# Scores and attention values in two row tiles of 64 partitions over two PSUM banks, masked copies of half the size

## The chip, the cores and the metric

The kernel runs on one core of a Trainium2 chip. The metric is the device time of one execution in microseconds; the kernel before takes 351.6 us (median of 3 runs, 351.21 to 352.28). PE is the matrix engine (TensorE), PEld its weight loads, DVE the vector engine, ACT the scalar engine, POOL is GpSimd, SP is the engine that issues most DMAs.

## The reference, cut to what matters

The input is 128 images of 3 x 64 x 64. Each becomes 16 tokens of 256 channels (2048 tokens in all). Then come a gated convolution over an image's 16 tokens, a low-rank feed-forward part, an attention layer and a feed-forward part with ternary weights. All is float32 but for the last part. The change touches the attention. `x` there is the layer-normed stream, B = 128 images, T = 16 tokens, H = 16 heads of D = 16 channels:

```python
q, k, v = split(x @ W_attn + b_attn, 3)          # to_heads: B, H, T, D
s = einsum('bhtd,bhsd->bhts', q, k)
s = s - s.mean(axis=-1, keepdims=True)
mad = abs(s).mean(axis=-1, keepdims=True) + 1e-06
s = where(causal, s / mad * score_gain, -1000.0)
r = maximum(s, 0.0) ** 4
att = r / (r.sum(axis=-1, keepdims=True) + 1e-06)
y = einsum('bhts,bhsd->bhtd', att, v)            # back to B, T, C
return y @ W_proj + b_proj
```

A score exists only between tokens of one image and within one head, so each true product is 16 x 16 x 16.

## The kernel before

The 2048 tokens go through in 8 chunks of 256 (16 images, two token tiles `t` of 128; the 256 channels are two channel tiles `ct` of 128). Every engine runs a list of steps written out by hand, `PE_TEXT`, `ACT_TEXT`, `DVE_TEXT`, `POOL_TEXT` and `SP_TEXT` (lines 51 to 115); `scores.3` is step `scores` of chunk 3. In `PE_TEXT` the digits behind a colon are the PSUM banks (of eight, 512 float32 each) that the step writes; `bank_free` (line 570) waits until the last user of each has been read. An engine takes its steps strictly in the order of its list, so a step that waits holds all behind it.

The steps of the attention for a chunk, in the order of their data:

- `k`, `q`, `vv` (PE, lines 585 and 577): the three products, with `wqkv_sb`.
- `ke`, `qe` (ACT, lines 496 and 504) take k and q out of PSUM, transposed (channels on the partitions).
- `kpar` (DVE, line 929) takes each image's mean off the keys and writes `k_par`, two buffers, one with the even images (other columns zero), one with the odd. `vpar` (line 943) does the same for the values by even and odd heads.
- `qa` (ACT, line 514) and `qp` (POOL, line 408) write `q_blocks`: for each of the eight heads `g` of a channel tile one copy of q (128 x 512) with all but that head's 16 partitions set to zero by a scale of 0 or 1 from `image_sb`. ACT makes four of the copies, POOL four. Both wait until the scores of the chunk before have been computed, as `q_blocks` is one buffer.
- `scores` (PE, line 700): 32 matrix products. Each has 32 columns of `k_par` as weights (two images, of which one is zero) over all 128 partitions, and 128 moving columns of `q_blocks` (8 heads x 16 tokens of one image); the second (`e` = 1) accumulates onto the first. The four `j` write the four groups of 32 PSUM partitions, each of them a column tile of the array. All go to one bank.
- `sabs` (ACT, line 522) reads the scores as absolute values, `mask` (DVE, line 955) reads them again, one instruction of 128x512, and frees the bank. `sqa`, `sqb` square twice.
- `sumsa`, `sumsb` (PE), `den` (DVE), `spread` (PE), `smul` (DVE): the sums, their inverse, and the division.
- `aa` (ACT, line 536) and `ap` (POOL, line 418) write `att_blocks`, eight masked copies by image, as `qa` and `qp` do.
- `av` (PE, line 738): 32 products like those of `scores`, weights from `v_par`, moving columns from `att_blocks`, into one bank. `yt` (ACT, line 544) takes it out, `proj` (PE, line 753) projects it, `addproj` (DVE) adds.

A float32 product shows in the trace as two PE rows, each with a weight load of its own: `scores` and `av` have 64 pairs per chunk each.

Around it: `patch`/`patchb` (line 628), `v`, `u`, `wo` are the first two layers, `conva` to `convd` (DVE, line 909) the convolution, `ffa`/`ffb` (line 666) a product in two row tiles of 64 partitions over two banks, `g0` to `g3`, `m0` to `m3`, `qmax`, `qn0`/`qn1`, `t4a`/`t4b`, `da`/`db`, `fin` the last layer. The input chunks go through four buffers `xT`, of which two are the memory of `gated` (line 270). The raw ternary weights are loaded into `q_blocks` and `att_blocks` (line 272), which the attention needs only later; `wabs` (ACT), `wsum` (PE), `wmean`, `tb` (DVE) and `tern` (ACT) make ternary weights of them.

Of the kernel before, what the change touches and what calls it, by code (L numbers as in the profile page):

```python
# [12 lines left out]
P = 128  # L13
# [15 lines left out]
HPC = P // HD  # L29
CONV = ("conva", "convb", "convc", "convd")  # L30
# [3 lines left out]
BY_PART = {"b_qk": 2 * CT, "decay": CT, "gain": 1, "image_of": IPT, "causal": SEQ, "identity": P, "b1": FF}  # L34
# [17 lines left out]
    patch.0:0 tturn0.0:1 patchb.0 tmm0.0 patch.1:2 patch.2:3 turn0.0:4 tturn1.0 patchb.1 tmm1.0 v.0:5 u.0:6  # L52
    patchb.2 tturn2.0 turn0.1:7 wsum.0:0 patch.3:4 tmm2.0 u.1:2 tturn3.0 v.1:5 tmm3.0 turn0.2:6 patchb.3 u.2:7
    v.2:3 patch.4:0 patch.5:2 patchb.4 patchb.5 patch.6:1 wo.0:6 wo.1:5 patchb.6 patch.7:3 turn1.0:7 patchb.7
    u1.0:4 turn0.3:6 turn1.1:5 ffa.0:67 u1.1:4 u.3:5 v.3:0 ffb.0:67 u2.0:4 wo.2:5 turn0.4:0 u2b.0 ffa.1:67
    v2.0:0 ffb.1:45 u2.1:6 u.4:7 u2b.1 turn1.2:4 v.4:5 v2.1:0 turn2.0:7 u1.2:6 wo.3:4 k.0:5 ffa.2:67 q.0:0
    turn2.1:5 vv.0:4 ffb.2:67 k.1:0 u2.2:5 scores.0:4 u2b.2 sumsa.0:6 v2.2:7 q.1:0 sumsb.0 vv.1:5 turn1.3:4
    spread.0:7 turn2.2:0 wo.4:6 scores.1:5 k.2:4 av.0:7 q.2:0 proj.0:6 sumsa.1:5 vv.2:4 sumsb.1 scores.2:7
    turn1.4:0 u1.3:6 sumsa.2:4 turn3.0:0 u1.4:6 spread.1:5 g0.0:06 g1.0:75 sumsb.2 spread.2:0 g2.0:46 av.1:0
    g3.0:74 ffa.3:56 proj.1:0 av.2:7 ffb.3:45 proj.2:6 u2.3:7 t4a.0:0 u2b.3 ffa.4:45 t4b.0:6 v2.3:0 da.0:7  # L60
    ffb.4:45 turn3.1:6 db.0 u2.4:0 u2b.4 g0.1:45 turn3.2:6 v2.4:0 turn2.3:7 g1.1:42 k.3:6 g2.1:75 turn0.5:4
    g3.1:02 q.3:6 v.5:7 vv.3:4 u.5:0 t4a.1:5 g0.2:26 t4b.1:7 da.1:4 turn2.4:0 scores.3:5 db.1 sumsa.3:2 g1.2:76
    k.4:0 g2.2:54 q.4:7 sumsb.3 g3.2:01 vv.4:5 wo.5:4 spread.3:7 turn0.6:6 scores.4:0 v.6:2 sumsa.4:6 u.6:4
    av.3:1 turn1.5:7 proj.3:2 t4a.2:4 u1.5:1 da.2:7 t4b.2:4 db.2 ffa.5:01 sumsb.4 wo.6:4 ffb.5:01 u2.5:7
# [1040 lines left out]
```

## Time and profile before

| what | value |
|---|---|
| median of 3 runs | 351.6 us |
| profiled execution, its own time | 351.17 us |
| its span, first to last instruction | 349.4 us |
| granted clock of PE, mean | 0.985 |
| PE / PEld / DVE / ACT / POOL busy | 316.8 / 245.2 / 289.7 / 205.6 / 112.2 us |

The span is 1.8 us shorter than the profiled execution's time; the rest lies around it. PE's busy time counts each matrix product until its modelled end, so a PE that starts too few products can still look busy: the distance between the starts in the timeline tells more. The row views used below are the page (its slices are of 8.7 us), sums by window, the timeline by engine, groups by line, and the waits.

### The profile page before, as it was taken

To read this page: it belongs to the slowest core of one execution; us is meant where nothing else is said; L and a number is where in the kernel's file an instruction comes from. 1 tells how busy PE (TensorE), PEld (TensorE's weight loads), DVE (VectorE), ACT (ScalarE), POOL (GpSimd) and SP (SyncE) were. 2 spreads that over 40 slices of the span, in tenths; PEclk is the share of its full clock that TensorE was granted. 3 is DMA by queue.
4 is the path that set the end of the run, shared out by engine and by line. 5 is a ranking of instruction groups with operands and counts; after the bars stand their busy time and mean duration, and the time that the engine had idled before them with its cause. 6 is when DMAs were issued, how large, how long until landed. Compare 5 with 4: busy or idle time off the path is not lost. (4 is left out here: it accounts for less than half of the span.)

```text
span 349.4 us, 7727 instructions
## 1 busy us (share of the span) xinstructions
PE 316.8 (91%) x2846; PEld 245.2 (70%) x2846; DVE 289.7 (83%) x818; ACT 205.6 (59%) x338; POOL 112.2 (32%) x165
## 2 busy tenths in 40 slices
PE   7899999999998999789899989797999999998735
PEld 5787888777776787467577767566776778676324
DVE  4435899999999747549799999899999859988993
ACT  4067703186484864686666644647748968693523
POOL 5211002533352842233341243026444442361100
PEclk9999999999999999899999999999999999999978
DMA  8999200000000000000000000000000000000001
GB/s 286 428 412 369 92 2 0 0 4 2 0 0 4 2 2 2 0 2 3 31 2 2 30 3 2 30 2 1 3 2 0 2 2 3 5 28 32 30 3 60
DMA packets 5461, 16.43 MB, mean 47 GB/s; under 512 B 512, under 2 KB 2736, under 8 KB 5040
## 3 DMA queue, kind: packets, MB, share of 16 engines
q1 hardware_dynamic: 5200, 15.80, 11.6%
q8 instruction: 23, 0.38, 0.5%
q10 hardware_dynamic: 224, 0.15, 0.1%
q14 instruction: 14, 0.11, 0.1%
HBM read 13.84 MB, written 2.10 MB: 46 GB/s over the span
## 5 line engine op out<-in xcount | busy, mean ns | idle before, releaser
L923 DVE SCALAR_TENSOR_TENSOR o<-v,taps,o 128x192 f32<-128x192 f32 (+14 forms) x240 | 71.0, 365 | 0.0
L397 POOL TENSOR_SCALAR ve<-mv 128x2 f32<-128x2 f32 x32 | 8.6, 269 | 136.1 <-DVE mv L821 135.9
L406 POOL TENSOR_TENSOR h<-h,by_row_sb 128x512 f32<-128x512 f32 x16 | 26.1, 1631 | 22.6 <-DVE z L829 22.6
L424 POOL TENSOR_SCALAR att_blocks<-att,by_part_sb 128x512 f32<-128x512 f32 x32 | 22.5, 721 | 28.7 <-issue 18.5
L589 PE MATMUL banks<-zT,attn_sb 128*128 128x256 f32 x128 | 31.2, 387 | 0.0
L829 DVE TENSOR_SCALAR z<-h,mv,rstd 128x256 f32<-128x256 f32 x64 | 27.1, 464 | 4.7 <-POOL rstd L400 4.1
L589 PE MATMUL banks<-zT,mixer_sb 128*128 128x256 f32 x128 | 30.6, 385 | 0.0
L415 POOL TENSOR_SCALAR q_blocks<-qT,by_part_sb 128x512 f32<-128x512 f32 x32 | 24.7, 791 | 15.9 <-ACT qT L511 15.7
L436 ACT ACTIVATE zT<-banks 128x512 f32<-128x512 f32 x24 | 14.4, 600 | 24.0 <-PE banks L647 23.5
L489 ACT ACTIVATE hid<-banks,by_part_sb 128x256 f32<-128x256 f32 x64 | 25.2, 483 | 5.2 <-PE banks L673 5.1
L589 PEld LDWEIGHTS banks<-zT,attn_sb 128*128 128x128 f32 x128 | 23.5, 190 | 4.5 <-issue 0.8
L589 PEld LDWEIGHTS banks<-zT,mixer_sb 128*128 128x128 f32 x128 | 23.6, 190 | 4.1 <-issue 1.1
L1010 DVE TENSOR_TENSOR gated<-gated,banks 128x512 f32<-128x512 f32 x32 | 20.9, 679 | 6.3 <-ACT gated L559 5.7
L559 ACT ACTIVATE gated<-banks,qs 128x512 f32<-128x512 f32 x32 | 21.7, 685 | 7.2 <-PE banks L774 7.2
L436 ACT ACTIVATE gated_qT<-banks 128x1024 bf16<-128x1024 f16 x16 | 16.1, 1024 | 16.8 <-PE banks L784 16.8
L818 DVE BATCH_NORM_STATS2 stats<-h 128x6 f32<-128x256 f32 x64 | 24.1, 418 | 1.1
L637 PE MATMUL banks<-wp_sb,xT 128*128 128x256 f32 x96 | 22.5, 386 | 2.4 <-DMA xT<-in_x 2.3
L400 POOL TENSOR_TENSOR rstd<-ve,half_pow 128x2 f32<-128x2 f32 x32 | 23.3, 728 | 2.7
L542 ACT ACTIVATE att_blocks<-att,by_part_sb 128x512 f32<-128x512 f32 x32 | 20.5, 718 | 3.3 <-PE banks L748 2.9
L814 DVE TENSOR_TENSOR h<-banks,h 128x512 f32<-128x512 f32 x24 | 16.4, 682 | 7.3 <-PE banks L581 7.2
L774 PE MATMUL banks<-wg_q,xqT 128*128 128x512 bf16 x64 | 19.5, 386 | 3.1 <-issue 1.6
L637 PE MATMUL banks<-wp_sb,gated 128*128 128x256 f32 x96 | 21.9, 380 | 0.0
(152 smaller groups left out, 716.6 us busy)
## 6 DMA issues: line engine op xcount, KB each, us to landing
gated<-in_x SPq DMA_DIRECT2D x4, 768.0 KB, 7.9
xT<-in_x SPq DMA_DIRECT2D x3, 768.0 KB, 8.5
q_blocks<-in_w_gate_up SPq DMA_DIRECT2D x1, 2048.0 KB, 14.5
out<-h SPq DMA_DIRECT2D x8, 256.0 KB, 2.1
att_blocks<-in_w_down SPq DMA_DIRECT2D x1, 1024.0 KB, 16.5
attn_sb<-in_attn SPq DMA_DIRECT2D x1, 1024.0 KB, 10.6
wp_sb<-in_w_patch SPq DMA_DIRECT2D x3, 256.0 KB, 3.7
xT<-in_x SPq DMA_DIRECT2D x3, 256.0 KB, 4.3
```

The source lines that it names most:

```text
L400: pool.tensor_tensor(rstd[g][:, :], ve[g][:, :], half_pow[:, :], ALU.pow).then_inc(rstd_ready[n], 1)
L406: pool.tensor_tensor(h[g][:, :, :], h[g][:, :, :], bias[:, None, :].to_broadcast([P, TT, HID]), ALU.add).then_inc(biased[n], 1)
L415: ins = pool.tensor_scalar(q_blocks[:, :, g, :], qT[b][:, :, :], image_sb[:, g:g + 1], 1.0, ALU.mult, ALU.mult)
L424: ins = pool.tensor_scalar(att_blocks[:, :, g, :], att[b][:, :, :], image_sb[:, g:g + 1], 1.0, ALU.mult, ALU.mult)
L436: act.activation(dst, src, func, **how).then_inc(banks.out_of(op, c), 1)
L489: act.activation(hid[:, f, :].rearrange("p (t s) -> p t s", t=TT), banks.both(src, c)[:, :, n * P:(n + 1) * P], ACT.Gelu_apprx_tanh, bias= ...
L559: act.activation(gated[b][:, t, n * HALF:(n + 1) * HALF], banks.at(GATE[i], c, 0), ACT.Silu, scale=qs[b][:, 2, t:t + 1]).then_inc(banks.ou ...
L589: ins = pe.matmul(banks.at(op, c)[:, n * CHUNK:(n + 1) * CHUNK], weights[:, ct, first + n * P:first + (n + 1) * P], src[:, ct, :], start=( ...
L637: ins = pe.matmul(banks.at("patch", c)[:, t * HID:(t + 1) * HID], xT[c % XT_BUFS][:, k, tok(t)], wp_sb[:, k, :], start=(k == 0), stop=(k = ...
L818: link(vec.bn_stats(stats[g][:, t, :], h[g][:, t, :]))
L829: return [vec.tensor_scalar(slot[:, t, :], h[g][:, t, :], mv[g][:, t, 0:1], rstd[g][:, t:t + 1], ALU.subtract, ALU.mult) for t in range(TT)]
L923: link(vec.scalar_tensor_tensor(dst[:, :, lag:], src[:, :, 0:SEQ - lag], tap, dst[:, :, lag:], ALU.mult, ALU.add))
```

## The change

- `scores` and `av` are cut in two row tiles (`HALVES` = 2): partitions 0 to 63 and 64 to 127. Each holds four of a tile's eight heads (or images), so that a product has 64 partitions and `GROUP * SEQ` = 64 moving columns in place of 128 and 128. There are 64 products in each step in place of 32. The halves write two banks, 256 columns of each.
- `q_blocks` and `att_blocks` have four copies in place of eight: `half_sb` marks the partition's group within its half, one copy holds head g on partitions 0 to 63 and head g + 4 on 64 to 127. ACT and POOL make two of each in place of four. `att_blocks` is laid out flat.
- `mask` is two instructions of 128x256, one from each bank. `sabs` and `yt` read both banks in one instruction. A bank pair is freed by one count on the first of the two.
- All four `xT` have memory of their own. The raw gate weights go to `q_blocks`, the raw up weights to `gated[0]` (two DMAs with a semaphore each, in place of one), the raw down weights to `att_blocks`; the scratch of `wabs` is `gated[1]`.
- All five lists are in a new order, and the banks are given anew.

```diff
+GROUP = HPC // 2
+HALVES = 2
...
 PE_TEXT = """
...
-    v2.0:0 ffb.1:45 u2.1:6 u.4:7 u2b.1 turn1.2:4 v.4:5 v2.1:0 turn2.0:7 u1.2:6 wo.3:4 k.0:5 ffa.2:67 q.0:0
-    turn2.1:5 vv.0:4 ffb.2:67 k.1:0 u2.2:5 scores.0:4 u2b.2 sumsa.0:6 v2.2:7 q.1:0 sumsb.0 vv.1:5 turn1.3:4
+    u2.1:7 wo.2:5 u2b.1 turn2.0:1 turn0.4:3 v2.1:4 k.0:7 v.4:1 q.0:5 turn1.2:3 turn2.1:4 vv.0:7 k.1:1
+    scores.0:34 q.1:5 sumsa.0:7 wo.3:1 sumsb.0 scores.1:34 u1.2:5 vv.1:1 spread.0:5 ffa.2:34 turn1.3:7 sumsa.1:1
...
 DVE_TEXT = """
...
-    mask.6 q3.5 qmax.4 kpar.7 m0.5 qn0.4 vpar.7 qn1.4 den.6 m1.5 mask.7 fin.3 smul.6 den.7 m3.5 m2.5 smul.7
+    m0.4 m2.4 smul.6 m1.4 fin.3 kpar.7 m3.4 qmax.4 vpar.7 mask.7 qn0.4 addproj.6 qn1.4 den.7 q3.6 smul.7 m0.5
...
 SP_TEXT = """
-    xload.0 lrest.0 lmix.0 lposb.0 xload.1 xload.2 llow.0 lraw.0 ldown.0 xload.3 xload.4 xload.5 lattn.0 xload.6
-    lv1.0 xload.7 store.0 store.1 store.2 store.3 store.4 store.5 store.6 store.7
+    xload.0 xload.1 lv1.0 lrest.0 lposb.0 lmix.0 lraw.0 llow.0 xload.2 ldown.0 lattn.0 xload.3 xload.4 xload.5
+    xload.6 xload.7 store.0 store.1 store.2 store.3 store.4 store.5 store.6 store.7
...
-        q_blocks = sb("q_blocks", [P, CT, HPC, CHUNK])
-        att_blocks = sb("att_blocks", [P, TT, IPT, HID])
+        q_blocks = sb("q_blocks", [P, CT, GROUP, CHUNK])
+        att_blocks = sb("att_blocks", [P, GROUP, TT * HID])
...
-                    for g in range(HPC // 2, HPC):
-                        ins = pool.tensor_scalar(q_blocks[:, :, g, :], qT[b][:, :, :], image_sb[:, g:g + 1], 1.0,
+                        for r in range(HALVES):
+                            pool.wait_ge(*banks.full("scores", c - 1, r))
+                    for g in range(GROUP // 2, GROUP):
+                        ins = pool.tensor_scalar(q_blocks[:, :, g, :], qT[b][:, :, :], half_sb[:, g:g + 1], 1.0,
...
-                                    ins = pe.matmul(banks.at(op, c)[32 * j:32 * j + 32, t * HID + ct * P:t * HID + (ct + 1) * P],
-                                                    k_par[e][b][:, ct, t * P + 32 * j:t * P + 32 * j + 32],
-                                                    q_blocks[:, ct, :, image * SEQ:(image + 1) * SEQ],
-                                                    start=(e == 0), stop=(e == 1))
-                    ins.then_inc(banks.ready_of(op, c), 1)
+                                    for r in range(HALVES):
+                                        rows = slice(r * P // 2, (r + 1) * P // 2)
+                                        first = (t * CT + ct) * GROUP * SEQ
+                                        ins = pe.matmul(banks.at(op, c, r)[32 * j:32 * j + 32, first:first + GROUP * SEQ],
+                                                        k_par[e][b][rows, ct, t * P + 32 * j:t * P + 32 * j + 32],
+                                                        q_blocks[rows, ct, :, image * SEQ:(image + 1) * SEQ],
+                                                        start=(e == 0), stop=(e == 1))
+                                        if (t, ct, e, j) == (TT - 1, CT - 1, 1, 3):
+                                            ins.then_inc(banks.ready_of(op, c, r), 1)
...
-                    vec.scalar_tensor_tensor(att[b][:, :, :].rearrange("p t (h s) -> p (t h) s", s=SEQ), per_image(banks.at("scores", c)),
-                                             0.0, causal_sb[:, None, :].to_broadcast([P, TT * HEADS, SEQ]), ALU.max, ALU.mult
-                                             ).then_inc(banks.out_of("scores", c), 1)
+                    for r in range(HALVES):
+                        ins = vec.scalar_tensor_tensor(per_image(att[b][:, r, :]), per_image(banks.at("scores", c, r)[:, 0:HID]), 0.0,
+                                                       causal_sb[:, None, :].to_broadcast([P, HID // SEQ, SEQ]), ALU.max, ALU.mult)
+                    ins.then_inc(banks.out_of("scores", c, 0), 1)
```

`av` is cut in the same way as `scores`.

## Rows read from the trace of the kernel before

**Rows 1.** The page: busy time of each engine, then four lines of the 40 slices.
```profile
PE 316.8 (91%) x2846; PEld 245.2 (70%) x2846; DVE 289.7 (83%) x818; ACT 205.6 (59%) x338; POOL 112.2 (32%) x165
...
PE   7899999999998999789899989797999999998735
...
DVE  4435899999999747549799999899999859988993
```

**Rows 2.** Sums by window: length, PE, PEld, DVE, ACT, POOL busy (count), clock, DMA.
```profile
0.00:37.00 37.00, 33.60 (x158) 27.07 (x159) 17.41 (x62) 18.95 (x22) 10.01 (x27) 1.00 0.88 354
37.00:105.00 68.00, 66.89 (x412) 54.68 (x412) 67.08 (x209) 34.12 (x58) 20.49 (x25) 1.00 0.04 13
105.00:150.00 45.00, 40.84 (x506) 31.82 (x506) 30.64 (x86) 28.21 (x51) 18.77 (x28) 0.96 0.01 2
150.00:300.00 150.00, 138.98 (x1360) 105.24 (x1358) 135.11 (x370) 100.50 (x177) 55.12 (x75) 1.00 0.02 7
300.00:320.00 20.00, 18.79 (x298) 15.55 (x299) 17.07 (x39) 12.22 (x19) 6.93 (x11) 1.00 0.08 28
320.00:349.40 29.40, 17.67 (x121) 10.87 (x118) 22.42 (x56) 11.60 (x15) 0.93 (x2) 0.88 0.08 28
```

**Rows 3.** Timeline of PE over one `scores` step (start us, length us, what).
```profile
105.85 0.43 PE L710 MATMUL banks<-q_blocks,keven 128*32 128x128 f32 x8
...
107.41 0.40 PE L710 MATMUL banks<-q_blocks,kodd 128*32 128x128 f32 x8
```

**Rows 4.** Windows of the same step's start, its instructions alone (PE, then PEld).
```profile
105.85:105.88 0.03, 0.02 (x4) 0.02 (x4) 1.00 0.00 0
105.88:105.98 0.10, 0.10 (x4) 0.10 (x8) 1.00 0.00 0
105.98:106.01 0.03, 0.03 (x8) 0.03 (x8) 1.00 0.00 0
```

**Rows 5.** Timeline of PE: a step in two row tiles, then the smallest same-tile pair.
```profile
80.97 1.16 PE L673 MATMUL banks<-low,v_sb 64*128 64x128 f32 x16
...
11.77 0.23 PE L617 MATMUL banks<-rpe_w_sb,rhT 32*16 32x32 f32 x2
```

**Rows 6.** Groups by line (busy us, mean ns): eight-column products, and the smallest ones.
```profile
L726 PE MATMUL banks<-by_part_sb,s_abs 128*128 128x8 f32 x64 | 8.0, 252 | 0.0
...
L617 PE MATMUL banks<-rpe_w_sb,rhT 32*16 32x32 f32 x6 | 0.7, 193 | 0.0
```

**Rows 7.** Groups by line: the masked copies on ACT and POOL.
```profile
L520 ACT ACTIVATE q_blocks<-qT,by_part_sb 128x512 f32<-128x512 f32 x32 | 20.5, 718 | 0.5
L542 ACT ACTIVATE att_blocks<-att,by_part_sb 128x512 f32<-128x512 f32 x32 | 20.5, 718 | 3.3 <-PE banks L748 2.9 <-DVE att L984 0.3
L415 POOL TENSOR_SCALAR q_blocks<-qT,by_part_sb 128x512 f32<-128x512 f32 x32 | 24.7, 791 | 15.9 <-ACT qT L511 15.7
L424 POOL TENSOR_SCALAR att_blocks<-att,by_part_sb 128x512 f32<-128x512 f32 x32 | 22.5, 721 | 28.7 <-issue 18.5 <-PE banks L748 10.1
```

**Rows 8.** Lines 748 and 710, what ended PE's idle time before them (us, times).
```profile
  ACT att_blocks L542: 3.6, 3
...
  POOL q_blocks L415: 0.7, 1
```

**Rows 9.** Groups by line on DVE: the mask, and its nearest kin with 256 columns.
```profile
L961 DVE SCALAR_TENSOR_TENSOR att<-banks,by_part_sb 128x512 f32<-128x512 f32 x8 | 5.5, 684 | 1.1 <-ACT s_abs L526 0.8 <-issue 0.2
L1035 DVE SCALAR_TENSOR_TENSOR h<-banks,qs,h 128x256 f32<-128x256 f32 x16 | 6.9, 472 | 3.1 <-PE banks L793 3.1
L953 DVE TENSOR_TENSOR veven<-banks,by_row_sb 128x256 f32<-128x256 f32 x8 | 3.3, 415 | 2.4 <-PE banks L581 2.4
```

**Rows 10.** Line 774, a wait that ended with a PSUM read by DVE (us, times).
```profile
  DVE h L814: 1.4, 1
```

**Rows 11.** Timeline: the fourth input chunk's product on PE, the first convolution on DVE.
```profile
29.08 2.84 PE L637 MATMUL banks<-wp_sb,gated 128*128 128x256 f32 x12
...
37.07 0.62 DVE L920 TENSOR_SCALAR o<-v,taps 128x256 f32<-128x256 f32 x2
```

More of the change, by code:

```diff
@@ L139, in __init__, with place @@
                     uses[b] += 1
-                    outs[b] += op not in ("ffa", "ffb")
                     last[b] = op, c
+                if op not in ("ffa", "ffb"):
+                    for b in map(int, taken[:1] if op in ("scores", "av") else taken):
+                        outs[b] += 1
     def at(self, op, c, k=0):
         return self.psum[:, self.use[op, c][k][0], :]
+    def place(self, use, bank):
+        return [u[0] for u in self.use[use]].index(bank)
     def both(self, op, c):
@@ L524, in _ @@
                         act.wait_ge(*banks.full("spread", c - 2))
-                    act.wait_ge(*banks.full("scores", c))
-                    act.activation(flat2(s_abs[b][:, :, :]), banks.at("scores", c), ACT.Abs).then_inc(abs_done, 1)
+                    for r in range(HALVES):
+                        act.wait_ge(*banks.full("scores", c, r))
+                    act.activation(s_abs[b][:, :, :], banks.both("scores", c)[:, :, 0:HID], ACT.Abs).then_inc(abs_done, 1)
                 elif op == "sqa":
@@ L539, in _ @@
                     if c:
-                        act.wait_ge(*banks.full("av", c - 1))
-                    for g in range(IPT // 2):
-                        ins = act.activation(att_blocks[:, :, g, :], att[b][:, :, :], ACT.Copy, scale=image_sb[:, g:g + 1])
+                        for r in range(HALVES):
+                            act.wait_ge(*banks.full("av", c - 1, r))
+                    for g in range(GROUP // 2):
+                        ins = act.activation(att_blocks[:, g, :], flat2(att[b][:, :, :]), ACT.Copy, scale=half_sb[:, g:g + 1])
                     ins.then_inc(att_lower, 1)
@@ L574, in bank_free @@
                     elif last:
-                        pe.wait_ge(banks.out[bank], banks.use[last][[u[0] for u in banks.use[last]].index(bank)][2] + 1)
+                        pe.wait_ge(*banks.taken(*last, 0 if last[0] in ("scores", "av") else banks.place(last, bank)))
             def row_tiles(op, c, lhsT, rhs, kt):
@@ L932, in _ @@
                     if c >= 2:
-                        vec.wait_ge(*banks.full("scores", c - 2))
+                        for r in range(HALVES):
+                            vec.wait_ge(*banks.full("scores", c - 2, r))
                     keys = kT[:, :, :].rearrange("p a (b s) -> p (a b) s", s=SEQ)
@@ L946, in _ @@
                     if c >= 2:
[L947 removed]
+                        for r in range(HALVES):
+                            vec.wait_ge(*banks.full("av", c - 2, r))
                     vec.wait_ge(*banks.full("vv", c))
@@ L955, in _ @@
                 elif op == "mask":
-                    vec.wait_ge(*banks.full("scores", c))
+                    for r in range(HALVES):
+                        vec.wait_ge(*banks.full("scores", c, r))
                     vec.wait_ge(abs_done, c + 1)
```

163 lines of the change are left out of this document (86 added, 77 removed).

## Prediction

> **What bounds the kernel now.** I read the page first for the busy shares, then the sums by window for where each engine stands idle, then the timeline of the step that is changed, then the groups by line for prices, and last the waits.
>
> The page has PE at 91% and DVE at 83% of the span, ACT at 59%, POOL at 32% [rows 1]. Neither of the two leaders bounds it alone, so I cut the span where the slices change [rows 2]. From 37 to 105 us DVE works 67.08 of 68 us: that is the convolution, and no `scores` or `av` falls there, since the first starts at 105.85 [rows 3]. From 105 to 320 us, which holds all 16 of them, PE is idle for 4.2 + 11.0 + 1.2 = 16.4 us of 215, and DVE for 14.4 + 14.9 + 2.9 = 32.2 us. After 320 us the last chunks' last layer runs, PE idle 11.7 us, DVE 7.0. So PE is the nearer bound of the middle, with DVE some 16 us behind it; the first 37 us are set by loads and a chain of short steps, the 68 after them by DVE, the last 29 mostly by DVE. What the change takes off PE can count in the middle only.
>
> **The products.** A `scores` step starts a group of 8 pairs (four products) every (107.41 - 105.85) / 7 = 0.223 us [rows 3], so it holds PE for 8 x 0.223 = 1.78 us, a mean of 1.78 / 64 = 28 ns a pair. Is that the columns' time or the pairs' time? Within one step the windows tell: in the first 0.03 us all four column tiles start a product, and in the next 0.10 us none does, though weight loads do; the next four start from 105.98 on [rows 4]. So four pairs can start within 0.03 us, at most 7.5 ns apart, and then the engine waits until the tiles are through their 128 columns, some 0.11 us. The step is bound by columns. Half the columns are 0.055 us a round, and eight pairs at 7.5 ns are 0.06.
>
> Do two row tiles run side by side? `ffa` does that already: 16 pairs with 128-column weights and 128 moving columns take 1.16 us, 73 ns a pair with the tail [rows 5]. The `sums` step, on all 128 rows with weights as wide and only 8 moving columns, takes 8.0 / 64 = 125 ns a pair [rows 6]. So both loads and products overlap between row tiles. Rows and columns split at once, eight tiles, are in no row; I take it that they add up. The closest bound of one tile's own pace is the pair of 32 columns, two of which take 0.23 us at 0.193 for one, so the second starts about 0.04 us after the first [rows 5, 6]; with 32 more columns (at the 0.055 us per 64 above) that is 0.065. So a round of eight is between 0.055 and 0.065 us; I take 0.06. A step has 128 / 8 = 16 rounds: 0.96 us (0.88 to 1.04) in place of 1.78. Saved: 0.82 x 16 steps = 13.1 us of PE (11.8 to 14.4). What it is if the eight don't run so is in the rivals.
>
> How much of 13.1 arrives? PE would be idle for 16.4 us and DVE for 32.2 us of the middle [rows 2]; take 13.1 out of the length and DVE has 19 left. Two engines that hand work to each other through in-order lists don't both reach that; I take three quarters, 9.8 us (bounds: a quarter, 3.3, and the whole).
>
> **The masked copies.** 64 copies are no longer made: on ACT (20.5 + 20.5) / 2 = 20.5 us, on POOL (24.7 + 22.5) / 2 = 23.6 us [rows 7]. Neither engine bounds, so their busy time is worth nothing. What counts is that `q_blocks` and `att_blocks` are whole some 2 x 0.7 = 1.4 us sooner. PE was held by them for 3.6 us in three waits and 0.7 in one [rows 8]; of these 4.3 us I take 2.0, since the rest of the chain (`spread`, `smul`, the projections) is late next. Bounds: 0 and 4.3.
>
> **The mask.** Two of 128x256 in place of one of 0.684 us. The kin are 0.472 (reads PSUM, the same operation) and 0.415 [rows 9]: 0.94 or 0.83, so +0.26 or +0.15 each. I take the same operation: 8 x 0.26 = +2.1 us of DVE; in a stretch where DVE works 182.8 of 215 us [rows 2] that is +1.8 (bounds 0.5 and 2.1). `sabs` and `yt` read as many elements as before, from two banks: 0.
>
> **Two banks in place of one.** `scores` and `av` hold a pair of eight banks from their start until `mask` and `yt`. PE waits behind a bank, and all of its list with it, if the last reader is late. The nearest row is the one wait of PE that ended with a DVE read of PSUM, 1.4 us [rows 10]. The steps are shorter and `sabs` and `mask` follow at once; I take 0, bound +2.8 (two more such waits).
>
> **The start.** The up-front loads stand in another order: 0.5 MB of `v1` and the 1 MB of `attn` now go ahead of `xload.3`, at 354 GB/s in this stretch [rows 2] 4.2 us more. The step that needs it, `patch.3`, ran at 29.08 [rows 11]; in the new list `u.1` and `v.1`, some 3.7 us of PE, run ahead of it, so it is due at about 33, when it has landed. Moving the loads out of SP's waits for `patch` holds nothing else up: no store comes before them. DVE's long run began with the first convolution at 37.07 [rows 11] and hangs on the same short chain. Worth 0, bounds -2 and +2. The input buffers of their own change no wait: there are four before and after. They, and the up weights in `gated[0]`, cost nothing.
>
> **The new order.** `scores.0` and `scores.1` come a few steps earlier in PE's list, ahead of `ffa.2`. In the end DVE has, after `mask.7`, a few more steps than before (`qn0.4`, `qn1.4`) and some fewer (`fin.3`, `smul.6`). I take 0 for both, bounds -4 and +4; that is the least known term.
>
> **The sum.** 351.2 (the profiled execution, 0.4 under the median) - 9.8 - 2.0 + 1.8 + 0 + 0 + 0 = 341.2, and 0.4 for the median: 341.6; I say 341.5.
>
> **Rivals.**
>
> 1. *A pair costs what it costs* (slower). The mean of 28 ns a pair would be the engine's rate for a load and a product, and the burst of four only what a queue had ready. There are 128 pairs a step now: 3.56 us, +1.78 x 16 = +28.5 us on the engine that bounds. 351.2 + 28.5 - 2.0 + 1.8 is 379.5. It turns slower from about 14 ns a pair, where 128 pairs take the old 1.78 us. Against it: the gap of 0.10 us without a start, which a rate of the engine wouldn't leave [rows 4]. For it: no row has so many pairs in a run. 7%. The Trainium skill (TensorE: Matmul & The Clock Gate, "Wait — 56ns, not 53.3ns?") has a floor of about 25 ns between starts however few the columns, which would be this rival; the same page ("Measured speedup vs the span model") has about 4 ns from tile to tile. TensorEngine Tiling, "Instruction Overhead", says not to take a tiling factor from a dimension that is already small, which 64 columns are. The trace's four starts in 0.03 us speak against the floor across tiles.
>
> 2. *The eight tiles don't add up*: the row halves take turns, and the step stays at 1.78 us. 351.2 - 2.0 + 1.8 + 0.4 = 351.4. Against it the pace of `ffa` [rows 5, 6]. 7%.
>
> 3. *DVE takes over*: a quarter of the 13.1 arrives, as bank pairs and DVE's list hold PE elsewhere. 351.2 - 3.3 - 1.0 + 2.1 + 0.4 = 349.4; 346.5 to 350.5 belongs here. For it: DVE's 9s from slice 18 on [rows 1]. 15%.
>
> 4. *PE is the whole bound*: all of it arrives and the copies' 4.3 with it. 351.2 - 13.1 - 4.3 + 0.5 + 0.4 = 334.7; 332 to 337 is here. 15%.
>
> 5. *The order costs more than the steps save*: bank pairs +2.8, order +4, start +2, mask +2.1, and a quarter of the saving, 351.6 + 10.9 - 3.3 = 359.2 at most; above 352.7 in 4%.
>
> **How the numbers follow.** The forecast, 337 to 346.5, has 52%. About 0.3% (1.1 us) is what a measurement of this kernel can tell from no change: same is 350.5 to 352.7. Faster: 0.52 + 0.15 + 0.15 and a little of rival 2, less a little of 3: 0.81. Same: rival 2 for the most part, 0.08. Slower: rivals 1 and 5, 0.11. The range of 8 in 10 goes from 333 (within rival 4) to 351.5 (rivals 3 and 2); left out are rivals 1 and 5 and the low end of 4.
>
> **What the profile after will show.** Right: line of `scores` with 1024 rows of 64*32 and 128x64 or 64x64 columns, a step's first to last start near 0.95 us; PE's busy time some 13 us less, ACT's 20, POOL's 24; DVE about 2 more; DVE's idle time between 105 and 320 down to some 20 us. Wrong: pairs 25 ns apart all through a step (rival 1); steps of 1.7 us (rival 2); new waits of PE on `s_abs`, `att` or `yT` reads (banks); a first convolution much after 37 us; DVE as idle as before with PE idle more (the order). It would also be wrong if the half clock, which PE was granted briefly in two places [rows 2], came more often because PE pauses more.

## The result, and the profile after

| | median | range | runs | ratio to before [95%] |
|---|---|---|---|---|
| before | 351.46 us | 351.21 to 352.28 | 4 | 1 |
| after | 348.05 us | 347.53 to 348.68 | 4 | 0.990 [0.9875, 0.9925] |

The change makes the kernel 3.4 us faster, 1.0%. The prediction had 341.5 us, so the sign was right and the size was not: two thirds of the gain are missing. 348.05 lies above its forecast of 337 to 346.5 and within the wider range of 333 to 351.5. A kernel has now and then an execution at a lower clock that is some per cent longer, and where one fell among a run's own, the median without it is given too. The profiled execution took 347.53 us (span 345.6), against 351.17 (349.4) before.

The page of the kernel after, which answers to [rows 1]: busy times, slices, and the queue that fetches instructions.

```profile
PE 308.3 (89%) x3860; PEld 241.6 (70%) x3870; DVE 284.9 (82%) x826; ACT 188.4 (54%) x308; POOL 95.4 (28%) x133
...
PE   7999999998998998999777999889988999998735
...
q8 instruction: 31, 0.51, 0.6%
```

ACT lost 17.2 us of work and POOL 16.8, where I had 20 and 24. PE lost 8.5 us, not 13, and it has 1014 more matrix products in its rows. The last line is one that I hadn't looked at: 31 packets of instructions, 16 KB each. The page before has 23:

```profile
q8 instruction: 23, 0.38, 0.5%
```

The sums by window, as in [rows 2]:

```profile
37.00:105.00 68.00, 64.81 (x503) 53.69 (x502) 66.96 (x209) 27.19 (x48) 22.79 (x23) 1.00 0.04 13
105.00:150.00 45.00, 41.47 (x763) 32.11 (x764) 36.08 (x105) 29.47 (x54) 14.45 (x21) 1.00 0.01 3
150.00:300.00 150.00, 133.96 (x2030) 104.22 (x2038) 129.13 (x364) 90.49 (x155) 43.76 (x58) 0.99 0.03 9
300.00:320.00 20.00, 18.80 (x334) 13.74 (x314) 18.44 (x51) 12.08 (x18) 3.76 (x6) 1.00 0.05 16
```

Between 105 and 320 us PE is idle for 3.5 + 16.0 + 1.2 = 20.8 us, which was 16.4. DVE is idle for 31.4, which was 32.2. So PE was given less to do and stands still for longer, and DVE did not take over. What holds PE? The groups by line, with the wait before each at the end:

```profile
L729 PE MATMUL banks<-q_blocks,keven 64*32 64x64 f32 x512 | 11.6, 227 | 2.3 <-issue 1.3 <-DVE kodd L965 0.6 <-ACT q_blocks L530 0.4
L729 PE MATMUL banks<-q_blocks,kodd 64*32 64x64 f32 x512 | 11.5, 223 | 4.0 <-issue 4.0
L771 PE MATMUL banks<-att_blocks,veven 64*32 64x64 f32 x512 | 10.8, 227 | 0.4 <-POOL att_blocks L433 0.4
L771 PE MATMUL banks<-att_blocks,vodd 64*32 64x64 f32 x512 | 10.8, 224 | 0.0
```

The shapes are as forecast, 64 rows by 32 columns of weights and 64 moving columns, and the waits for the copies have shrunk: for all copies PE waited 4.3 us in [rows 8], and waits 1.7 now (0.9 and 0.4 in front of `av`, 0.4 in front of `scores`). But the second group of `scores` has 4.0 us in front of it that end with "issue", which is to say with nothing that the profile shows, and `kodd` is never the first of a step. The time is lost in the middle of steps. The timeline of PE over one `scores` step, its first row, the rows around the stop and the step behind it:

```profile
176.76 0.34 PE L729 MATMUL banks<-q_blocks,keven 64*32 64x64 f32 x16
...
177.59 0.33 PE L729 MATMUL banks<-q_blocks,kodd 64*32 64x64 f32 x10
179.55 0.24 PE L729 MATMUL banks<-q_blocks,kodd 64*32 64x64 f32 x1 [1.64 <-issue]
...
179.75 0.34 PE L729 MATMUL banks<-q_blocks,kodd 64*32 64x64 f32 x9
180.02 1.05 PE L817 MATMUL banks<-wd_q,gated_qT 128*128 128x256 bf16 x8
```

The first 94 pairs start within 0.94 us, the next one 1.86 us after its forerunner. In 11 of the 16 steps there is no such stop, and first to last start is 1.26 to 1.27 us: 10 ns a pair, against 1.68 us before. Five steps, all of them `scores`, stop once: for 1.86, 1.35, 1.73, 1.05 and 0.38 us, 6.4 us together. So the steps gave up 16 x 0.42 = 6.7 us, and the stops took 6.4 of it back.

Where they are is regular. Counting every instruction of PE in the trace from the start (the products, the weight loads and those that only wait for or set semaphores), all five fall at 187 to 191 modulo 256; without the semaphore instructions they would be at 54, 16, 245, 215 and 190. And 256 instructions are what one more packet stands for: 2038 more products and loads on the page, 8 more packets. The DMA view of 176.0 to 178.5 us has one packet, and the trace has it begin at 176.675 us, just ahead of the step:

```profile
q8 instruction: 1, 0.02, 3.3%
```

3.3% of 16 engines for 2.5 us is 1.3 us for the packet. The stop ends 2.9 us after the packet began; the other four end 2.4, 2.8, 2.7 and 2.2 us after theirs. So my theory after the first look was: **PE's instructions come in blocks of 256, the fetch of a block starts after PE has entered the one before and takes 2.2 to 2.9 us, and a step that is itself 256 instructions long runs through its block in 1.3 us and stands.** By the same count PE had been in the block for 3.6 us when the packet of the stop above began, and for 0.6 to 1.9 us in the other four; what sets this delay no run shows. Before, the step is 128 instructions (and a few for semaphores) in 1.78 us, and none of the 16 steps stops.

### The profile page after: what moved, and what is told of

Its sections match the earlier page's. It is cut to its first block and busy times, and to the rows that moved or that the text cites. A ratio compares the mean times of both kernels' runs of the same rounds, so it can differ in the third digit from the quotient of the medians.

```text
span 345.6 us, 9741 instructions
## 1 busy us (share of the span) xinstructions
PE 308.3 (89%) x3860; PEld 241.6 (70%) x3870; DVE 284.9 (82%) x826; ACT 188.4 (54%) x308; POOL 95.4 (28%) x133
## 3 DMA queue, kind: packets, MB, share of 16 engines
q1 hardware_dynamic: 5344, 15.80, 11.8%
## 5 line engine op out<-in xcount | busy, mean ns | idle before, releaser
L947 DVE SCALAR_TENSOR_TENSOR o<-v,taps,o 128x128 f32<-128x128 f32 (+14 forms) x240 | 70.7, 367 | 0.0
L404 POOL TENSOR_SCALAR ve<-mv 128x2 f32<-128x2 f32 x32 | 10.6, 330 | 143.9 <-DVE mv L845 143.9
L653 PE MATMUL banks<-wp_sb,xT 128*128 128x256 f32 x192 | 44.5, 386 | 1.0 <-DMA xT<-in_x 1.0
L653 PEld LDWEIGHTS banks<-wp_sb,xT 128*128 128x128 f32 x192 | 35.8, 191 | 7.0 <-DMA xT<-in_x 2.1
L605 PE MATMUL banks<-zT,mixer_sb 128*128 128x256 f32 x128 | 32.4, 400 | 1.1 <-issue 0.8
L413 POOL TENSOR_TENSOR h<-h,by_row_sb 128x512 f32<-128x512 f32 x16 | 26.7, 1674 | 11.6 <-DVE z L853 11.6
L445 ACT ACTIVATE zT<-banks 128x512 f32<-128x512 f32 x24 | 14.1, 596 | 26.8 <-PE banks L663 26.8
L853 DVE TENSOR_SCALAR z<-h,mv,rstd 128x256 f32<-128x256 f32 x64 | 24.6, 428 | 4.0 <-POOL rstd L407 3.9
L423 POOL TENSOR_SCALAR q_blocks<-qT,by_part_sb 128x512 f32<-128x512 f32 x16 | 16.4, 1038 | 33.9 <-issue 22.2
L689 PE MATMUL banks<-low,v_sb 64*128 64x128 f32 x256 | 18.6, 284 | 3.0 <-ACT hid L498 1.9
L689 PEld LDWEIGHTS banks<-low,v_sb 64*128 64x128 f32 x256 | 15.7, 187 | 7.8 <-issue 7.8
L701 PE MATMUL banks<-hid,lowrank_sb 128*64 128x256 f32 x128 | 17.4, 392 | 3.3 <-ACT hid L498 3.3
## 6 DMA issues: line engine op xcount, KB each, us to landing
q_blocks<-in_w_gate_up SPq DMA_DIRECT2D x1, 1024.0 KB, 10.7
```

What stands on the lines that cost most here:

```text
L413: pool.tensor_tensor(h[g][:, :, :], h[g][:, :, :], bias[:, None, :].to_broadcast([P, TT, HID]), ALU.add).then_inc(biased[n], 1)
L445: act.activation(dst, src, func, **how).then_inc(banks.out_of(op, c), 1)
L605: ins = pe.matmul(banks.at(op, c)[:, n * CHUNK:(n + 1) * CHUNK], weights[:, ct, first + n * P:first + (n + 1) * P], src[:, ct, :], start=( ...
L653: ins = pe.matmul(banks.at("patch", c)[:, t * HID:(t + 1) * HID], xT[c % XT_BUFS][:, k, tok(t)], wp_sb[:, k, :], start=(k == 0), stop=(k = ...
L689: ins = pe.matmul(banks.at(op, c, t)[:, n * P:(n + 1) * P], v1_sb[t * RANK:(t + 1) * RANK, f * P:(f + 1) * P], low[b][t * RANK:(t + 1) * R ...
L853: return [vec.tensor_scalar(slot[:, t, :], h[g][:, t, :], mv[g][:, t, 0:1], rstd[g][:, t:t + 1], ALU.subtract, ALU.mult) for t in range(TT)]
```

## The experiments

The first question was which part of the change the 3.4 us come from. Five kernels take it apart: lists old or new, products old or new, eight copies or four. Beside them the kernel before had medians of 351.2 to 351.5 us.

**1. The new lists alone.** `e1_order_alone`: the kernel after with the old products, the single mask and eight copies; two of the input buffers are in the memory of `gated` again.

```diff
-                                    for r in range(HALVES):
...
+                                    ins = pe.matmul(banks.at(op, c)[32 * j:32 * j + 32, t * HID + ct * P:t * HID + (ct + 1) * P],
+                                                    k_par[e][b][:, ct, t * P + 32 * j:t * P + 32 * j + 32],
...
-                    for g in range(GROUP // 2):
+                    for g in range(HPC // 2):
```

> The lists, banks and loads of the kernel after, with the products (32 of 128 partitions and 128 columns, one of the two banks written), the eight copies on each matrix buffer and the single mask of the kernel before; two input buffers share the memory of gated again. Theory A (the products gain little because PE runs out of instructions, and the rest of the gain is lists and copies): the lists alone are worth some -2 us, 349.5. Rival B (the products gain as predicted, and the new lists with their bank pairs give it back): 355 to 359, slower than the kernel before.

363.10 us, ratio 1.031 [1.028, 1.035]: with eight copies the new lists cost 11.6 us, more than either theory had. PE waits for copies for 2.8 us in front of `scores` and 6.1 in front of `av`, 8.9 against 4.3 before, which is less than half of the 11.6; the rest was not taken apart. From the list of what ended its idle time:

```profile
  ACT q_blocks L531: 2.8, 2
...
  ACT att_blocks L555: 4.5, 3
  POOL att_blocks L434: 1.6, 1
```

**2. The new lists and four copies.** `e2_order_half_copies`: the same with four copies and the input buffers of the kernel after; the products are still in their old shape and read each of the four copies twice, so the scores are not the reference's.

```diff
-                                                    q_blocks[:, ct, :, image * SEQ:(image + 1) * SEQ],
+                                                    q_blocks[:, ct, None, :, image * SEQ:(image + 1) * SEQ].to_broadcast([P, 2, GROUP, SEQ]),
```

> As the run with the lists alone, but with four masked copies in place of eight; each product reads the four copies twice, so its values are not the reference's scores, while its size and the rest are the same. The difference to the run with the lists alone is what the copies bring. Theory A: -2 us (347.5). Rival B: nothing, since neither ACT nor POOL bounds.

347.58 us, 0.989 [0.986, 0.993]. Without one row tile of 64, the whole gain is there. The short copies are worth 15.5 us in these lists. The input buffers, which differ between the two runs as well, are a small part of it at most: the first `scores` starts at 100.0 us here and at 100.9 there, and in neither run is a wait of PE for an input chunk among the long ones.

**3. The new products with eight copies.** `e3_products_eight_copies`: the kernel after, in which the row halves read four copies each of eight, with the input buffers of the first run.

```diff
-                                                        q_blocks[rows, ct, :, image * SEQ:(image + 1) * SEQ],
+                                                        q_blocks[rows, ct, r * GROUP:(r + 1) * GROUP, image * SEQ:(image + 1) * SEQ],
```

> The kernel after with eight copies, of which each row half reads four; input buffers as before. Against the run with the lists alone it is the products and masks by themselves. Theory A: -1 to +1 us beside the lists alone, with idle time of PE inside some scores and av steps that ends with issue, 4 to 9 us in total, and whole steps of 1.26 us. Rival B: -8 us or more.

363.84 us, 1.032 [1.025, 1.039], beside 363.10 of the first. So the new products (with the two banks and the two masks) are worth +0.7 us with eight copies and 348.05 - 347.58 = +0.5 us with four: nothing, within what can be measured. The stops don't explain this alone. Two steps stop here, for 1.58 and 1.66 us, fewer than theory A had; these 3.2 us are half of the 6.7 that the shorter steps give up, and still nothing arrives.

**4. The old lists and four copies.** `e7_before_half_copies`: the kernel before with only two copies by ACT and two by POOL, each read twice.

```diff
-                    for g in range(HPC // 2, HPC):
+                    for g in range(6, 8):
...
-                    for g in range(HPC // 2):
+                    for g in range(4, 6):
...
-                                                    q_blocks[:, ct, :, image * SEQ:(image + 1) * SEQ],
+                                                    q_blocks[:, ct, None, 4:8, image * SEQ:(image + 1) * SEQ].to_broadcast([P, 2, GROUP, SEQ]),
```

> The kernel before, its own lists and products, with four masked copies in place of eight (two on ACT, two on POOL); each product reads the four copies that are made twice, so its scores and attention values are not the reference's. Theory A: the copies brought 15.5 us in the new lists because these are written for short copies; in the old lists, written for long ones, they bring 2 to 5 us, 346.5 to 349.5. Rival (the copies are on the path in any order): 336 to 340.

345.18 us, 0.983 [0.980, 0.986]: 6.3 us from the copies alone, between the ranges of the two theories, and the fastest of these five. As in the second run its scores are not the reference's (four heads are computed twice, four not at all), so it gives a price and is no kernel to use. PE's waits for copies, 4.3 us in [rows 8], are 0.7 now, and the clock of 105 to 150 us is whole, where [rows 2] have 0.96.

```profile
  ACT att_blocks L543: 0.7, 2
...
105.00:150.00 45.00, 41.67 (x527) 33.39 (x528) 30.55 (x88) 24.99 (x43) 13.61 (x19) 1.00 0.01 2
150.00:300.00 150.00, 141.07 (x1424) 107.96 (x1431) 135.97 (x380) 89.85 (x161) 41.31 (x57) 1.00 0.02 8
```

**5. The whole change in the old lists.** `e9_old_lists`: all that the change does, with the five lists of before and only the bank numbers new; the diff is against the kernel before, one line of `PE_TEXT`.

```diff
-    turn2.1:5 vv.0:4 ffb.2:67 k.1:0 u2.2:5 scores.0:4 u2b.2 sumsa.0:6 v2.2:7 q.1:0 sumsb.0 vv.1:5 turn1.3:4
+    vv.0:5 ffb.2:23 k.1:6 u2.2:4 scores.0:23 u2b.2 sumsa.0:5 v2.2:6 q.1:4 sumsb.0 vv.1:6 turn1.3:2 spread.0:3
```

> The whole change (row halves, two banks, four copies, two masks, input buffers of their own) in the order of the kernel before; only the banks are given anew. If the gain is in the short copies and the products are worth nothing, this lands on the kernel with the old lists, old products and four copies: 345.2 us, within 3 either way by where the stops of the matrix engine fall. If the order of the kernel after were a part of its gain, this is slower than 348. If the products' 0.42 us a step arrived here, it would be 345.2 - 6 = 339.

348.32 us, 0.994 [0.992, 0.996]. Beside 345.18 the new products (with the two banks, the two masks and the input buffers) cost 3.1 us here; beside 348.05 the new lists are worth nothing. Two steps stop, for 1.32 and 2.50 us, at 189 and 182 modulo 256, and PE stands a third time in the products right behind the first `scores` step:

```profile
109.21 1.02 PE L699 MATMUL banks<-hid,lowrank_sb 128*64 128x256 f32 x6 [1.15 <-issue]
...
105.00:150.00 45.00, 40.21 (x823) 31.30 (x824) 29.84 (x88) 23.02 (x41) 13.41 (x19) 0.92 0.01 3
```

The three are 5.0 us of the 6.7 that the steps give up, so by the stops alone this kernel would be the faster one. The profiled execution, 350.85 us, also has half clock where the fourth experiment has none (0.92 against 1.00 from 105 to 150 us), but it is 2.5 us above the median, and the faster ones have the granted clock of the fourth experiment, 0.985. What in the new products costs the 3.1 us is therefore not shown.

The second question was whether the stops are the blocks' doing. If they are, they must move with the count of instructions and with nothing else.

**6. 128 instructions ahead.** `e4_shift_128`: 32 small products at the head of PE's list, where it waits for the first input anyway. Nothing else changes.

```diff
+            for _ in range(32):
+                pe.matmul(banks.at("patch", 0)[0:32, 0:16], ones[0:32, 0:32], ones[0:32, 0:16], start=True, stop=True)
```

> The kernel after with 32 small products (32x32 weights, 16 columns, four instructions each) ahead of PE's list, so that every later instruction of PE lies 128 places further on; they run while PE waits for the first load. In the kernel after, five scores steps stop in the middle, each at the same place modulo 256 instructions, just after a 16 KB instruction packet was asked for. Theory A (fetch of instruction blocks): the stops move to other steps; by the distances in the trace of the kernel after most blocks would then end inside a dense step, so stops of 1 to 2 us in seven or more steps, 10 to 18 us of PE in all, and 352 to 360 us. Rival (the stops are waits of the work itself): the same five steps stop and the time stays at 348.

368.05 us, 1.047 [1.040, 1.053]: 20 us lost by half a block of shift, more than the 4 to 12 of theory A. Six steps stop, for more than a microsecond each and 11.8 us in all, at 193 or 194 modulo 256. Four of them, three `av` among them, did not stop after; two are `scores` steps that did, and there the stop has moved by 64 pairs, half a block, from 62 to 126 and from 28 to 92. Two more stops stand elsewhere in the list at the same place (1.69 and 1.35 us). The six end 2.3 to 2.7 us after their packet began. The packet of the first one began at 109.86 us, as PE came to stand, 6.6 us after it had entered the block.

All eight are 8.4 us more than the five after. A part of the rest is in the clock. Windows of this kernel, around the first of these stops, in its second `scores` step: up to the stop, the stop, and behind it (PE, PEld, DVE, ACT, POOL, clock, DMA).

```profile
108.80:109.87 1.07, 0.98 (x100) 1.01 (x100) 1.04 (x4) 0.00 (x0) 0.00 (x0) 1.00 0.07 15
109.87:112.46 2.59, 0.21 (x24) 0.05 (x6) 2.38 (x10) 0.00 (x0) 0.94 (x2) 0.59 0.00 0
112.46:116.00 3.54, 3.54 (x41) 2.68 (x42) 1.43 (x5) 1.96 (x4) 0.43 (x1) 0.50 0.03 7
116.00:119.00 3.00, 3.00 (x25) 2.46 (x23) 1.26 (x3) 0.26 (x1) 0.84 (x1) 0.80 0.00 0
```

PE ran at the full 2.4 GHz and stood for 2.59 us; the clock fell while it stood, and for the 3.54 us after it was granted 1.2 GHz. The two other longest of the six, 2.12 and 2.73 us, have half clock behind them too (0.61 and 0.50 over the next 3.5 us); behind the three short ones (1.12, 2.01 and 1.24), the five after and the one of 2.50 us in `e9_old_lists` it was 1.00 at first. So a stop can cost clock, and need not. From 105 to 300 us its clock is 0.90 to 0.93 in four windows; after has 1.00, 0.97 and 1.00 there:

```profile
105.00:150.00 45.00, 37.36 (x600) 29.19 (x599) 30.05 (x92) 25.29 (x46) 13.17 (x19) 0.92 0.01 2
150.00:200.00 50.00, 44.84 (x645) 33.59 (x644) 39.53 (x110) 31.34 (x50) 8.72 (x13) 0.90 0.04 13
200.00:250.00 50.00, 45.29 (x516) 36.03 (x516) 41.30 (x118) 22.97 (x40) 19.33 (x22) 0.93 0.02 7
250.00:300.00 50.00, 43.73 (x760) 33.03 (x760) 38.68 (x108) 28.31 (x54) 10.88 (x17) 0.93 0.01 2
```

0.08 x 45 + 0.10 x 50 + 0.07 x 100 = 15.6 us of clock are missing against 1.5 after, an upper bound of 14 us. 8.4 and some part of 14 can cover the 20; how large that part is was not measured.

**7. 32 instructions ahead.** `e10_shift_32`, with 8 in place of the 32 small products.

```diff
-            for _ in range(32):
+            for _ in range(8):
```

> The kernel after with 8 small products (32 instructions of the matrix engine) ahead of its list, an eighth of a block of 256. Theory 'blocks of instructions': the stops keep their place modulo 256 and so move by 32 instructions, a quarter of a step, in the list; some steps lose theirs, others get one, and the time moves by some us in either direction (348 moved to 368 with 128 instructions). Rival, 'the 128 instructions of the earlier run cost 20 us by something else, like the work ahead of the list': a quarter of it, 5 us, is lost here.

347.42 us, 0.989 [0.986, 0.991]; no 5 us are lost, which rules out the rival. And the stop has moved as it must. The same `scores` step as above:

```profile
177.58 0.34 PE L732 MATMUL banks<-q_blocks,keven 64*32 64x64 f32 x16
...
178.24 0.36 PE L732 MATMUL banks<-q_blocks,keven 64*32 64x64 f32 x12
180.36 0.24 PE L732 MATMUL banks<-q_blocks,keven 64*32 64x64 f32 x1 [1.76 <-issue]
```

After 94 pairs there, after 78 here: 16 pairs, 32 instructions sooner, and in the list it is the same place modulo 256 (191). The third of the stops moved from 62 pairs to 46. These two are left, 3.1 us; the other three steps take 1.47, 1.32 and 1.27 us and stop no more.

**8. Prices by themselves.** `e5_bench`: series of products at PE's end, behind the last step of the kernel.

```diff
+            for row_tiles, col_tiles, cols in ((2, 4, 64), (2, 4, 32), (2, 4, 16), (1, 4, 64), (1, 4, 32), (2, 1, 64), (2, 1, 16)):
+                wide(40)
+                small(64, row_tiles, col_tiles, cols)
+            wide(40)
+            small(512, 2, 4, 64)
+            wide(40)
+            small(256, 1, 4, 128)
```

> The kernel after, and behind its last step on PE a series of products whose results nobody reads: 64 small products each with 8 tiles of 64, 32 and 16 columns, 4 column tiles of 64 and 32 columns, 2 row tiles of 64 and 16 columns, each series behind 40 wide products; then 512 small products in one run (8 tiles, 64 columns), and 256 of the shape before (4 tiles, 128 columns). Theory A (the pace of 9.9 ns a pair in the steps after is that of the instructions): 64 products in eight tiles take 1.26 us with 64, 32 and 16 columns alike; 4 tiles with 64 columns are bound by columns at 1.7 us and with 32 columns come down to 1.26 or less. Rival (eight tiles don't fully overlap in the array): half the columns give a clearly shorter series, 0.7 us. The run of 512 has 2048 instructions in eight blocks of 256; theory A: 3 to 4.5 us for each block, 25 to 36 us in all instead of 10, with stops each 256 instructions.

It ran once, 576.11 us. The timeline has each series as a row or two, 128 pairs of one shape:

```profile
361.25 1.49 PE L839 MATMUL banks<-wp_sb 64*32 64x64 f32 x128
...
380.13 1.29 PE L839 MATMUL banks<-wp_sb 64*32 64x32 f32 x128
...
398.81 1.26 PE L839 MATMUL banks<-wp_sb 64*32 64x16 f32 x128
...
417.47 1.99 PE L839 MATMUL banks<-wp_sb 128*32 128x64 f32 x128
```

First to last start is 1.27 us for 64 columns over eight tiles, 1.10 for 32 and 1.08 for 16: **8.5 ns a pair, below which fewer columns brought nothing**, and 10.0 at 64. So neither theory had it right: the series are not alike, and half the columns don't halve it. With four column tiles alone 64 columns take 1.78 us, 14 ns a pair, and 32 columns 8.7 ns, as with eight. So at 64 columns the second row tile does bring its share, from 14 to 10, and not to 7. (Two row tiles alone, with weights of 128 columns, take 56 ns a pair at 64 columns; their series at 16 fell into half clock for the most part and says nothing.) The long series, 1024 pairs of the new shape, then 512 of the old one:

```profile
515.74 1.47 PE L839 MATMUL banks<-wp_sb 64*32 64x64 f32 x128 [2.29 <-issue]
519.47 2.04 PE L839 MATMUL banks<-wp_sb 64*32 64x64 f32 x128 [2.26 <-issue]
523.20 2.04 PE L839 MATMUL banks<-wp_sb 64*32 64x64 f32 x128 [1.69 <-issue]
...
557.85 14.18 PE L839 MATMUL banks<-wp_sb 128*32 128x128 f32 x512
```

Windows of two periods of the long series and of the old shape (PE, PEld, DVE, ACT, POOL, clock, DMA):

```profile
515.74:519.47 3.73, 1.47 (x129) 1.32 (x129) 0.00 (x0) 0.00 (x0) 0.00 (x0) 0.76 0.02 4
519.47:523.20 3.73, 2.04 (x130) 1.82 (x129) 0.00 (x0) 0.00 (x0) 0.00 (x0) 0.50 0.02 4
557.85:571.90 14.05, 14.05 (x513) 13.91 (x512) 0.00 (x0) 0.00 (x0) 0.00 (x0) 1.00 0.02 5
```

Here the block shows itself: 128 pairs, 256 instructions, then a stop, every 3.73 us; over the whole series 27.5 us / 1024 = 27 ns a pair. The period is the same at a clock of 0.76 and at half clock, so what sets it is not the pace of the products; half clock came with the stops, and the old shape behind had full clock. That shape takes 13.9 / 512 = 27 ns a pair and never stops; 128 of its pairs take 3.5 us, near the 3.73 of a block. Where pairs follow one another for long, **eight tiles of 64 columns are no faster per pair than four of 128, and need twice as many**.

**9. Steps cut in two.** `e6_split`: after the first half of a `scores` or `av` step PE runs the next step of its list, then the second half (14 of the 16 steps).

```diff
+                        halves += [(op, c, (0,)), todo[n + 1] + ((0, 1),), (op, c, (1,))]
...
-                    for t in range(TT):
+                    for t in parts:
```

> The kernel after with 14 of its 16 scores and av steps cut in two on PE: the first token tile, then the step that follows in the list, then the second token tile. No instruction is added; dense runs are 128 instructions in place of 256. Theory A: the stops inside these steps (6.4 us in the kernel after) go all but for a small rest, and the time falls by 3 to 6 us to 342 to 345. Rival (the stops cost nothing since another engine bounds): 348, or 349 to 350 as the steps end later.

356.78 us (355.65 without the longest of its four executions, 361.08), 1.014 [1.010, 1.019]: slower than either theory had. The stops in steps fall from 6.4 to 4.1 us, and some 8 us are lost all the same. What the trace shows beside it is that those who wait for the end of a step wait longer: ACT's `s_abs` waits 23.3 us for `scores` (16.9 after), its `yT` 14.1 for `av` (6.9), DVE's mask 11.8 (6.9).

```profile
ACT s_abs L537 <- PE banks L746: 23.3, 8, 4.0
ACT yT L561 <- PE banks L788: 14.1, 8, 3.1
DVE att L1006 <- PE banks L746: 11.8, 4, 5.5
```

So it is no cure; whether these waits are the whole loss was not tested. `e8_split_shift` has the 32 small products, 128 instructions, ahead of that:

> The split steps together with the 32 small products ahead of the list that shift all of PE's instructions by 128 places. The shift alone cost 20 us. Theory A (blocks of instructions that end in dense runs): with runs half as long the shift costs little, 343 to 350. Rival (the 32 products cost their time in another way, at the start): 362 to 366.

358.94 us, 1.024 [1.017, 1.031], between the two ranges: the shift that costs 20 us with whole steps costs 3.4 by the ratios with steps of half a block (intervals that just overlap), and the stops in steps are 3.3 us in place of 11.8. A step long enough to run through a block is what makes the place of the blocks matter so much.

**10. Does it arrive?** `e12_even_alone`: the kernel after without the odd half of `scores` and `av`.

```diff
-                            for e in range(2):
+                            for e in range(1):
```

> The kernel after without the odd half of scores and av: 32 products (128 instructions) a step in place of 64; the scores of odd images and the values of odd heads are left out. All else runs as before. It asks how much arrives of what a step gives up, with no other change. A step should fall from 1.26 us to some 0.64 (a half step of the kernel with the steps cut in two), and since it is half a block of instructions long, most of the stops inside steps should go: 16 x 0.62 + 6.4 = 16 us of the matrix engine. The prediction's share of three quarters gives 348 - 12 = 336; the whole 332; the quarter of the rival 'DVE takes over' 344.

341.35 us, 0.968 [0.965, 0.972], beside 352.2 for the kernel before. A step takes 0.64 us, and one stop of 0.68 is left. PE gave up 16 x 0.62 + 5.7 = 15.6 us and 6.7 arrived (7.6 by the ratios to the kernel before), 0.43 to 0.49 of it. Part of the rest may be in the clock. This kernel's own times follow it, 340.44 us at a mean of 0.98 and 345.53 at 0.965. The latter is the profiled one, so its windows show more half clock than the median has: it has 0.92 from 105 to 150 us and 0.97 from 150 to 300, where after has 1.00 and 0.99.

```profile
105.00:150.00 45.00, 41.40 (x499) 31.37 (x500) 35.32 (x104) 28.63 (x52) 14.49 (x21) 0.92 0.01 2
150.00:300.00 150.00, 136.46 (x1485) 103.62 (x1483) 132.66 (x375) 91.54 (x158) 43.57 (x58) 0.97 0.03 9
```

**11. A better one.** `e11_old_lists_shift`: the whole change in the old lists with the 32 instructions ahead.

> The kernel with the old lists and the whole change, with the same 32 instructions ahead. Its scores and av steps are not side by side as often as in the new lists. Theory 'blocks': a few us from the one without them, in either direction, 342 to 350. Rival 'work ahead of the list': some 5 us slower than it.

346.87 us (345.90 to 347.38), 0.987 [0.985, 0.989], stops of 2.0 us in all. It has the lowest median of the kernels that leave nothing out, 4.4 us under the kernel before beside it and 1.2 under the one after (the last with overlapping intervals, as with 347.42 of the seventh). It is still 1.7 us above the fourth experiment, the old products with the same short copies. Its place rests on where blocks happen to end, so the next edit of PE's list could lose or move it.

## Why the prediction was wrong in size

**The products: the term that failed, twice over.** I had a step at 0.96 us (0.88 to 1.04) and 13.1 us saved. The step takes 1.27 where nothing stops it, outside my bounds. I read 7.5 ns a pair out of one burst of four starts [rows 4] and took it for a pace; for the first 32 pairs of a step it even holds (7.7 ns), over the other 96 it is 10.7 ns. That makes 6.7 us instead of 13.1. The stops then take 6.4, which no part of my text had. Net, PE was given about 1 us (with 0.8 that the half clock had cost one step before). In the two pairs of runs with fewer stops the new products brought no gain either (+0.7 and +3.1 us), so the stops are shown as one cause and not as the only one.

**Rival 1 was half right.** It said that the mean of 28 ns would be the rate and the burst what a queue had ready, at 7%. Over 1024 pairs that is what the bench shows, 27 ns a pair. In the kernel there is other work around each step, so the block that is already there covers most or all of the 128 pairs, and 3.56 us a step became 1.27 plus a stop in five of sixteen. My argument against it, the 0.10 us without a start, showed that four tiles were busy and told nothing of the supply. A row that does was on the page: the instruction packets, 23 of them, which I had not read. The Trainium skill (TensorE: Matmul & The Clock Gate, "Wait — 56ns, not 53.3ns?") has about 25 ns between starts as a floor; the trace doesn't agree for starts in different tiles, 10 ns a pair in every undisturbed step. The Trainium skill's TensorEngine Tiling, "Instruction Overhead", warns of splitting a dimension that is already small, and there the result agrees: 64 columns in twice the instructions brought nothing.

**The share that arrives.** I took three quarters. Of 15.6 us given up in the run without the odd half 6.7 to 7.6 arrived, 0.43 to 0.49. With that, even a true 13.1 would have brought 5.6 to 6.4 us. It is the share of one run and no constant.

**The copies.** I had -2.0, bounds 0 and -4.3; in the old lists they are -6.3, outside. I had counted PE's waits for them and nothing else. Those went nearly whole (4.3 to 0.7), and half clock in 105 to 150 us went with them (0.96 to 1.00, 1.8 us at most). What the remaining part is was not taken apart.

**The mask.** +0.26 us each was forecast. The groups by line have a mean of 0.419 us, which is +0.15 for a pair, and +0.5 us of DVE's busy time in all, as the two overlap a little:

```profile
L989 DVE SCALAR_TENSOR_TENSOR att<-banks,by_part_sb 128x256 f32<-128x256 f32 x16 | 6.0, 419 | 7.7 <-PE banks L729 6.9 <-issue 0.8
```

The kin that I had set aside, 0.415 in [rows 9], was the right one.

**The start, the banks, the order.** The first convolution starts at 37.18 us, 37.07 before: nothing, as forecast. I forecast nothing for the banks too; no wait of PE behind a bank pair stands out after, but no run changes the banks by themselves. The order, the least known term at 0 +-4, is -0.3 with the whole change (348.32 to 348.05) and +2.4 with old products and four copies (345.18 to 347.58), within its bounds. With eight copies it would have been +11.6: the two parts are not additive, and my sum treated them so.

**The sum with what was measured:** 351.5 - 0.4 (1 us of PE by 0.43) - 6.3 (copies) + 0.5 (mask) + 2.4 (order) = 347.7, against 348.05. It closes almost by itself, since copies and order are the differences of runs that lead from 351.5 to 347.58; what it tests is the small rest, +0.1 worked out against +0.5 measured. By the other way, the old lists, the parts are -6.3, +3.1 (products) and -0.3 (order). The gain of this kernel is that of the short copies; the eight tiles are there only because four copies need them.

**Rival 3** had the right time (349.4, 346.5 to 350.5), for a reason that didn't hold: DVE's idle time between 105 and 320 us stayed at 31 us, and it was PE that stood still (20.8 us of idle time, 16.4 before). Of what I said would show it wrong, "PE idle more with DVE as idle as before" is what came; I had put it down to the order, and experiment 5 says it was not.

## What to carry to other kernels

A pair's price has three sizes, and a short row shows only the smallest: what a burst takes, what a step takes, and what the supply of instructions keeps up. Before splitting products into more and smaller ones, count the instructions of the step against the 256 of a block and set the time that it is to take against the microseconds in which a block arrived here (3.73 in a run without pause); the instruction queue's row on the page is the place to look. And when a change rests on several parts, price the dull one (here, half as many copies) as carefully as the clever one: it may be the whole gain.

## What the runs showed of the hardware

- PE's instructions came in blocks of 256 (16 KB). In the long series of the bench a block took 3.73 us, at half clock too; a stop in a step lasted up to 2.7 us and ended 2.2 to 2.9 us after the packet began. The stops stand at 182 to 194 modulo 256, semaphore instructions counted, and move with the count of instructions.
- Kernels whose only difference was 0, 8 or 32 idle products at the start took 348.05, 347.42 and 368.05 us.
- Pairs into eight tiles (two by four) started 8.5 ns apart at 16 columns, 8.6 at 32 and 10.0 at 64; into four column tiles alone, 8.7 at 32 and 14.0 at 64.
- A stop of 2.59 us was followed by 3.54 us at 1.2 GHz, so that it cost more than its length; one of 2.50 us in another run was followed by full clock.
